# A decoder layer in one kernel: order of the self-attention loop's matmuls, maxima and copies

## The edit

In TensorE's order the two halves of a quad's natural scores become one block: the eight score matmuls of both halves, then the four mask matmuls, with a count after each half's masks. The turned maxima of quad k-1 are issued behind the value product of quad k-3 instead of ahead of the first turned half. On VectorE both maxima stand together ahead of the copy of the value product. On ACT the copies of the turned maxima stand between the first two and the last two exponentials of a step instead of ahead of all four. In step 0 the turns of the last but one tile of queries and keys follow the whole block. The work itself is the same.

```diff
--- before.py
+++ after.py
@@ -688,11 +688,12 @@
             qk_copy(NT - 2, 0)
             qk_copy(NT - 2, 1)
             for k in range(1, NI + 2):
+                if k >= 2:
+                    exps(k - 2, 0)
+                    exps(k - 2, 1)
                 if k <= NI:
                     shift_out(k - 1)
                 if k >= 2:
-                    exps(k - 2, 0)
-                    exps(k - 2, 1)
                     exps(k - 2, 2)
                     exps(k - 2, 3)
                 if k in LAST_TURNS:
@@ -1059,10 +1060,9 @@
             for k in range(NI + 1):
                 if k < NI:
                     score_max(k, 0)
+                    score_max(k, 1)
                 if k >= 3:
                     ot_out(k - 3)
-                if k < NI:
-                    score_max(k, 1)
                 if k == 0:
                     value_rows(NT - 1)
                     dve.wait_ge(x_hi, NT)
@@ -1483,24 +1483,27 @@
                 last.then_inc(x1_tr, 1)
 
 
-            def natural(i, c):
-
-                if c == 0 and i % HQ == 0:
+            def natural(i):
+
+                if i % HQ == 0:
                     pe.wait_ge(d_stk[i // HQ], NSTK)
-                if c == 0 and i >= NI // 2:
+                if i >= NI // 2:
                     pe.wait_ge(m_zero, 2 * (i - NI // 2) + 2)
-                if i == 0:
-                    pe.wait_ge(qkv_free, 3 * NT + (2, 4)[c])
-                else:
-                    pe.wait_ge(s_max, 2 * i + c - 1)
-                for hp in range(2):
+                for c in range(2):
+                    if i == 0:
+                        pe.wait_ge(qkv_free, 3 * NT + (2, 4)[c])
+                    else:
+                        pe.wait_ge(s_max, 2 * i + c - 1)
+                    for hp in range(2):
+                        for par in range(2):
+                            mm(ps[:, 2 * c + par, hp * SEQ:(hp + 1) * SEQ],
+                               stack(i, par, 0, hp)[:, c * P:(c + 1) * P], stack(i, par, 1, hp),
+                               start=hp == 0, stop=False)
+                for c in range(2):
                     for par in range(2):
-                        mm(ps[:, 2 * c + par, hp * SEQ:(hp + 1) * SEQ], stack(i, par, 0, hp)[:, c * P:(c + 1) * P],
-                           stack(i, par, 1, hp), start=hp == 0, stop=False)
-                for par in range(2):
-                    last = mm(heads(ps[:, 2 * c + par, :], 2)[:, :, c * P:(c + 1) * P], diagb[:],
-                              causb[:].unsqueeze(1).broadcast_to([P, 2, P]), start=False, stop=True)
-                last.then_inc(s_mm, 1)
+                        last = mm(heads(ps[:, 2 * c + par, :], 2)[:, :, c * P:(c + 1) * P], diagb[:],
+                                  causb[:].unsqueeze(1).broadcast_to([P, 2, P]), start=False, stop=True)
+                    last.then_inc(s_mm, 1)
 
             def turn_max(i):
 
@@ -1555,19 +1558,17 @@
             pe.wait_ge(d_crow, 6 * 16)
             for k in range(NI + 2):
                 if k < NI:
-                    natural(k, 0)
-                if 1 <= k <= NI:
-                    turn_max(k - 1)
+                    natural(k)
+                if k == 0:
+                    pe.wait_ge(qk_lo, 2 * NT - 4)
+                    turn_qk(NT - 2, 0)
+                    turn_qk(NT - 2, 1)
                 if k >= 2:
                     turned(k - 2, 0)
                 if k >= 3:
                     values(k - 3)
-                if k < NI:
-                    natural(k, 1)
-                if k == 0:
-                    pe.wait_ge(qk_lo, 2 * NT - 4)
-                    turn_qk(NT - 2, 0)
-                    turn_qk(NT - 2, 1)
+                if 1 <= k <= NI:
+                    turn_max(k - 1)
                 if k >= 2:
                     turned(k - 2, 1)
                 if k in LAST_TURNS:
```

## The computation

```python
q = _rope(q, cos, sin)
k = _rope(k, cos, sin)
scores = jnp.einsum('bqhd,bkhd->bhqk', q, k) * scale
causal = jnp.tril(jnp.ones((s, s), dtype=scores.dtype))
scores = scores + (1.0 - causal) * MASK_VAL
probs = jax.nn.softmax(scores, axis=-1)
ctx = jnp.einsum('bhqk,bkhd->bqhd', probs, v).reshape(b, s, e)
```

## Baseline

| | |
|---|---|
| time, median of 3 runs | 801.75 us (801.48 to 803.55) |
| profiled execution, its own time | 797.71 us |
| its span in the profile | 795.9 us |
| granted TensorE clock, mean | 0.984 (1.00 from 40 to 280 us) |
| busy over the span | PE 93%, DVE 63%, ACT 50%, POOL 45% |
| busy in 200 to 220 us | PE 20.00 us, DVE 15.02, ACT 15.14, POOL 1.19 |
| natural masks (L1501) | 128 matmuls, from 112.3 to 252.9 us |
| exponential (L632), mean of one | 595 ns, 128 of them |
| one copy of turned maxima (L590, stk), mean of one | 586 ns |

### Its profile

How to read it: one execution, slowest core, us unless ns; L and a number is a source line. 1 busy time by engine, 2 the same in 40 slices (tenths; PEclk the granted TensorE clock), 3 DMA queues, 4 the chain that set the end, 5 groups by cost and what they waited for, 6 DMA issues and landing times.

```text
span 795.9 us, 13080 instructions
## 1 busy us (share of the span) xinstructions
PE 741.9 (93%) x4520; PEld 534.9 (67%) x4520; DVE 504.7 (63%) x842; ACT 400.5 (50%) x756; POOL 358.3 (45%) x338
## 2 busy tenths in 40 slices
PE   5899999999999798889999999999999999968995
PEld 4778865555555576567777777777777777646863
DVE  4897677777776584346566566655666646567435
ACT  2251127777777443546565554754647646552111
POOL 3531014332001444774755747557565574535402
PEclk9999999999999999999999999999999999979898
DMA  8405990183830023120111201103011002000002
GB/s 323 177 7 110 159 174 2 34 127 58 142 108 1 23 57 107 28 80 14 54 40 26 79 13 47 45 26 76 16 40 40 0 21 85 0 0 1 1 1 106
DMA packets 23151, 48.70 MB, mean 61 GB/s; under 512 B 4622, under 2 KB 5390, under 8 KB 22414
## 3 DMA queue, kind: packets, MB, share of 16 engines
q1 hardware_dynamic: 23114, 48.20, 24.9%
HBM read 33.02 MB, written 2.10 MB: 44 GB/s over the span
## 4 chain that ended last, share of the span: by engine, by line
PE 73%; POOL 8%; issue 8%; DVE 7%; ACT 2%; DMA 1%; POOLq 0%; DVEq 0%; SPq 0%; ACTq 0%
PE ps L1397 29%; PE ps L1669 9%; PE ps L1401 7%; PE ps L1658 6%; PE ps L1544 4%; PE ps L1621 4%; PE ps L1528 3%; PE ps L1498 3%; PE ps L1531 2%; PE ps L1501 2%; PE ps L1615 2%; PE ps L1773 1%; POOL xres L479 1%; POOL small L490 1%; POOL prob L496 1%
## 5 line engine op out<-in xcount | busy, mean ns | idle before, releaser
L1397 PE MATMUL ps<-x1T,wqs 128*128 128x512 f32 x768 | 191.0, 398 | 1.4 <-DVE x1T L1098 1.4
L1397 PEld LDWEIGHTS ps<-x1T,wqs 128*128 128x128 f32 x768 | 141.8, 190 | 29.5 <-DVE x1T L1098 1.6
L1040 DVE TENSOR_REDUCE small<-ps 128x4 f32<-128x1024 f32 x64 | 78.0, 1223 | 14.9 <-PE ps L1501 13.5
L731 ACT ACTIVATE sq<-ps 128x512 f32<-128x512 f32 x64 | 38.1, 596 | 96.1 <-PE ps L1397 95.5
L632 ACT ACTIVATE pt<-ps 128x512 f32<-128x512 f32 x128 | 69.5, 595 | 30.6 <-PE ps L1531 29.9
L1397 PE MATMUL ps<-ws,xs 128*128 128x512 f32 x288 | 67.5, 392 | 1.6 <-POOL ws L384 0.8
L490 POOL TENSOR_TENSOR small<-small,mhalf 128x8 f32<-128x8 f32 x32 | 52.6, 1644 | 25.7 <-DVE small L1140 25.7
L1397 PEld LDWEIGHTS ps<-ws,xs 128*128 128x128 f32 x288 | 53.5, 188 | 13.1 <-POOL ws L384 1.2
L433 POOL COPY vst<-vx 128x128 f32<-128x128 f32 x32 | 9.4, 295 | 108.5 <-PE ps L1544 105.2
L496 POOL TENSOR_TENSOR prob<-prob,maskx 128x512 f32<-128x512 f32 x32 | 41.3, 1290 | 37.4 <-DVE prob L1146 37.4
L1658 PE MATMUL ps<-wxs,vsp 128*128 128x512 f32 x192 | 54.5, 419 | 2.6 <-DVE vwa L1172 1.8
(11 more groups left out here) (179 smaller groups left out, 1438.9 us busy)
## 6 DMA issues: line engine op xcount, KB each, us to landing
stk<-cpt SPq DMA_DIRECT2D x96, 128.0 KB, 6.1
wqraw<-in_wqT SPq DMA_DIRECT2D x32, 256.0 KB, 2.6
wxraw<-in_woT SPq DMA_DIRECT2D x32, 256.0 KB, 2.7
wraw<-in_wqkv SPq DMA_DIRECT2D x3, 1024.0 KB, 11.7
kvraw<-in_wkT SPq DMA_DIRECT2D x2, 1024.0 KB, 7.0
kvraw<-in_wvT SPq DMA_DIRECT2D x2, 1024.0 KB, 10.9
xraw<-in_xT SPq DMA_DIRECT2D x8, 256.0 KB, 6.1
xres<-in_x SPq DMA_DIRECT2D x8, 256.0 KB, 2.7
```

The lines of the kernel that those rows point to most:

```text
L731: nc.scalar.activation(sq[:, j % 2, sl], ps[:, nh, :], ACT.Square)
L1040: nc.vector.tensor_reduce(heads(top_of(i, c), 2), ps[:, 2 * c:2 * c + 2, :].rearrange("p r (j k) -> p r j k", j=2), AX.X, ALU.max).then_in ...
L1397: last = mm(dst, left(a, k), right(b, k), start=at_ == 0, stop=at_ == len(n) - 1)
```

## Timing with the edit

The edit cost 0.95% of the run time.

The changed kernel is slower: 809.58 us (808.47 to 812.61, 5 runs) against 802.67 us of the kernel before (801.48 to 804.67, 5 runs). The ratio is 1.0095, 95% interval 1.0066 to 1.0123, or about 7.6 us; the two medians are 6.9 us apart.

What follows compares the result with a forecast made beforehand. VectorE's latency was taken to become the bound: about 6 us more over 30 quads, plus about 0.5 us for two late turns, giving an expected 808.0 us, range 802.0 to 812.5; chance of slower 0.75.

Steps and rivals of the forecast that it cites:

- TensorE was the bound before: Loop of 32 quads, about 112 to 253 us: chain of waits is TensorE alone, 4.50 us a quad; ACT and VectorE wait.
- TensorE's own work falls by 0.11 us a quad, to 4.39: Loop of quads: four masks in a row save one step of about 0.11 us, 3.5 us in all if nothing else binds.
- VectorE's order maximum, maximum, copy becomes the bound, with 4.66 to 4.83 us a quad: TensorE's next quad waits for the turn of VectorE's value-product copy; that loop closes in 4.66 to 4.83 us, over 4.50.
- A second loop through ACT needs 4.6 us: Value product, turned maxima, both shift copies (1.2 us), two exponentials (1.1 us), back to turned scores: an estimated 4.6 us.
- About 0.2 us for 30 quads, 6 us: Loop of quads: VectorE's latency as the bound adds about 0.2 us x 30 quads, 6 us more.
- Late turns of the last queries and keys, which wait for a later shift copy, 0.5 us: Two late turns of the last queries and keys now wait for a later shift copy, adding about 0.5 us.
- The other side, 798.3 us if both loops fit: Copy's release hidden, both loops within TensorE's 4.39 us: full 3.5 us kept, 798.3 us; chance of faster 0.12.

## Looking back

### Why the prediction was right in its size and wrong in the loop that it named

The forecast was slower, 808.0 us in a range of 802.0 to 812.5; measured were 809.58 us against 802.67. In what follows the turned half is one half of the scores that TensorE makes again with the keys on the partitions, and a shift copy is ACT's copy of the turned maxima into the stacked queries, two a quad.

The main cause of the loss is a loop of waits through ACT, which the new place of the turned maxima closed. With them behind the value product, ACT's two shift copies (1.20 us) can't start until the value product (1.00 us) and the turn are through, and ACT idles 0.34 us ahead of them; the last two exponentials (1.09 us) stand behind the copies, and the next first turned half waits for those. First turned half and masks 0.83, value product 1.00, turn 0.33, copies and exponentials with their gaps 2.34, and 0.14 from ACT's end to the turned half close a loop of 4.63 us, over TensorE's 4.50 of before. Moving the turned maxima ahead of the value product, and nothing else, cut the period from 4.63 to 4.31 us and brought the kernel to 798.4 us, below the kernel before (ratio 0.9958, 0.9932 to 0.9984). Leaving out one of the two shift copies cut the period to 4.25 us and the time to 796.19 us.

Step by step:

- **TensorE was the bound before: right.** The period was 4.50 us with no gap in TensorE's chain.
- **TensorE's own work falls by 0.11 us a quad, to 4.39: mis-sized.** With one shift copy left out, TensorE's chain has no gap and gives 4.25. The four masks in a row took 0.54 us against 2 x 0.33, which is the forecast 0.12. What was missed is the eight stack products (the score matmuls) in a row: they took 0.67 us from their start to the masks, against 2 x 0.43. The turned maxima, now behind the value product instead of behind masks, took 0.31 against 0.22, and the first turned half 0.43 against 0.47.
- **VectorE's order maximum, maximum, copy becomes the bound, with 4.66 to 4.83 us a quad: wrong.** With maximum, maximum, copy unchanged the quad took 4.31 us when only the turned maxima were moved ahead of the value product, and 4.25 us when only the second shift copy was left out, so VectorE's loop needs no more than that. Putting the copy back between the maxima left the period at 4.63 us and the time at 809.24 us; it clears VectorE's order less well, since there the next scores wait for the late second maximum. In the kernel without the second shift copy the terms of that sum measured: from the start of the scores to the first maximum 1.10 us, where 1.31 was worked out from two separate runs of four products; the two maxima 2.28 with the step to the copy, where 2.52 with the gaps was taken; copy and release 0.57, where it was 0.52 to 0.69; and 0.31 as forecast, 4.26 together.
- **A second loop through ACT needs 4.6 us: right in size, and this was the one that binds.** It was ranked behind VectorE's, at 4.66 to 4.83, and so was not carried into the sum.
- **About 0.2 us for 30 quads, 6 us: the term was too large, and the ends of the loop were left out.** The period added 0.13 us a quad, about 4 us over 30 quads; between the divisions of quad 8 and quad 28 that is 2.6 us. The rest came at the ends. With the order of before on TensorE and ACT in steps 0 to 2 and 32 alone the kernel took 805.22 us, 4.4 us less. Of the ends a part is the granted clock. In the last three quads, which took 18.93 us against 16.40 before and 17.15 with the old order there, the clock fell to 0.50 in the kernel after, behind idle stretches of TensorE of 1.51 and 1.94 us, and the low clock stands over 1.2 of the 1.8 us given back. At the entry it fell in every trace with a changed order, with the old entry too. How the 4.4 us divide between waits and clock stays open. Nor is the whole difference from the kernel before made of waits: at a mean clock of 0.968 to 0.972 the kernel before took 804.00 us (7 executions), which leaves about 5.6 us to the 809.58. The near agreement of 808.0 and 809.6 is luck: a period increase forecast too large, for a loop that does not bind, made up for ends and a clock that were not counted. (The terms of the forecast add up to 808.25, not 808.0.)
- **Late turns of the last queries and keys, which wait for a later shift copy, 0.5 us: right.** TensorE stood idle for 0.53 us behind ACT's shift copy ahead of each of the two turns. Quads 5 to 7 took 15.50 us, 1.6 over three periods of 4.63; before they took 14.49, 1.0 over three periods of 4.50, so the change added 0.6.
- **The other side, 798.3 us if both loops fit: the loops did not fit in this kernel,** and its figure is close only by chance to the 798.4 us of the kernel with the turned maxima moved: it was worked out from 4.39 us a quad, and there the ACT loop takes 4.31.

### What to carry to other kernels

In a pipeline of in-order engines, write down each closed loop (from one instruction to the same one of the next step, through every engine that it passes) and rank the loops by their sums before one is named; here the forecast had them at 4.6 and at 4.66 to 4.83 us, and the wrong one was picked. Ask of each moved instruction what the slowest chain behind it now waits for: a short turn of 0.33 us put behind a product of 1.00 us delayed 2.3 us of ACT's work. And count the first and last steps by themselves, where less work fills a wait: here they held 4.4 us, a part of it clock.

### What the runs showed of the hardware

- **Stack products of 53 rows cost little in a long run.** Four in a row took 0.43 us to the next kind of matmul and eight took 0.67, so the second four cost 0.24 us, 0.06 each, while a bf16 mask of the same 256 columns on all 128 rows took about 0.11 from start to start. The stack products alternate between partitions 0 to 52 and 64 to 116. The Trainium skill, "TensorE: Matmul & The Clock Gate", Part 3 (The mechanism), states that matmuls in different row groups of the array can run at the same time, and that a weight load overlaps matmuls in flight when it goes to another row group; the 0.06 against 0.11 us agrees with that.
- **The clock fell in the filling of the pipeline.** In the kernel after the granted clock was 0.50 from 120 to 128 us, which is 1.2 GHz, after a stretch from 112 to 120 us in which TensorE was busy 5.47 of 8 us; the four turned products took 0.80 us there instead of 0.50. It fell as well where the old entry kept TensorE busy 6.98 of 8 us, and it did not fall in the profile of the kernel before with 6.94 of 8. All five traces with a changed order have it, and only the one of the kernel before (797.71 us) has not. So the order of the entry is not shown to cause it, and how much of the 3.3 us at the entry the clock makes stays open. The Trainium skill, "TensorE: Matmul & The Clock Gate", Part 1 (What's actually happening), states that the gate passes full or half rate by how busy the array has been of late; the level of 0.50 agrees.
- **The chain of waits shows one path where two arrive together.** With the copy back between the maxima it named TensorE for nearly the whole quad, though each first turned half still started 0.14 us behind ACT's exponential.
